# AdaLN-conditioned mixture of experts: half 1's router logits from raw channels, a new load order at the start, one store on another queue

**Trace summary.** The page is one execution under the profiler, slowest core; times in us unless marked ns, Lnnn a source line. Parts: engine busy times, 40 slices in busy tenths (PEclk is TensorE's granted clock), DMA queues, the critical chain, the costliest instruction groups (busy, mean ns, idle before and its releaser), DMA issues.

```text
span 286.2 us, 4459 instructions
## 1 busy us (share of the span) xinstructions
PE 280.4 (98%) x1264; PEld 232.4 (81%) x1264; DVE 167.9 (59%) x261; ACT 112.4 (39%) x219; POOL 108.8 (38%) x75
## 2 busy tenths in 40 slices
PE   7999999999999999999999999999999999999995
PEld 7788888788888888888888888888888888888883
DVE  1778555866555456665545566655545666555553
ACT  2768542444443223444432234444322344443230
POOL 2000494443443344433424444334334443343340
PEclk9999999999999999999999999999999999999999
DMA  4621589543244444433244444423444443432204
GB/s 119 217 77 59 165 281 228 135 127 103 84 101 101 126 128 128 128 96 111 68 119 119 128 128 127 113 88 94 107 111 128 128 128 97 115 98 56 73 0 147
DMA packets 17696, 33.55 MB, mean 117 GB/s; under 512 B 2746, under 2 KB 8378, under 8 KB 17692
## 3 DMA queue, kind: packets, MB, share of 16 engines
q1 hardware_dynamic: 17644, 33.37, 41.9%
q0 software_dynamic: 48, 0.13, 0.2%
HBM read 32.18 MB, written 1.31 MB: 117 GB/s over the span
## 4 chain that ended last, share of the span: by engine, by line
PE 94%; DMA 2%; DVE 1%; issue 1%; ACT 0%; DVEq 0%; ACTq 0%; POOLq 0%
PE gate_ps L649 10%; PE acc L651 10%; PE gate_ps L651 10%; PE acc L649 10%; PE gate_ps L650 10%; PE acc L650 10%; PE up_ps L649 10%; PE up_ps L651 10%; PE up_ps L650 10%; PE acc L661 1%; DMA gathered<-in_cond_w,table_row 1%; DMA itok_sb<-in_itok 1%; PE acc L735 0%; PE acc L734 0%; PE acc L687 0%
## 5 line engine op out<-in xcount | busy, mean ns | idle before, releaser
L313 POOL TENSOR_TENSOR inter<-inter,route_bc 128x512 f32<-128x512 f32 x64 | 103.9, 1625 | 163.3 <-DVE inter L511 132.1
L517 DVE TENSOR_TENSOR inter_lo<-inter,inter_hi 128x512 fp32r<-128x512 f32 x64 | 74.5, 1167 | 0.2 <-ACT inter_hi L366 0.2
L352 ACT ACTIVATE dp_hi<-dp_raw 128x256 fp32r<-128x256 f32 x32 | 13.3, 419 | 150.8 <-PE acc L651 150.8
L502 DVE TENSOR_TENSOR dp_lo<-dp_raw,dp_hi 128x256 fp32r<-128x256 f32 x32 | 14.9, 468 | 92.2 <-ACT dp_hi L352 92.2
L649 PE MATMUL gate_ps<-h_hi,gu_hi 128*128 128x512 f32 x128 | 50.1, 391 | 0.2 <-DVE gu_lo L496 0.2
L511 DVE TENSOR_TENSOR inter<-silu_sb,up_ps 128x512 f32<-128x512 f32 x64 | 44.0, 687 | 10.6 <-ACT silu_sb L359 5.3
L649 PE MATMUL up_ps<-h_hi,gu_hi 128*128 128x512 f32 x128 | 49.9, 390 | 0.0
L650 PE MATMUL gate_ps<-h_lo,gu_hi 128*128 128x512 f32 x128 | 49.8, 389 | 0.0
L651 PE MATMUL gate_ps<-h_hi,gu_lo 128*128 128x512 f32 x128 | 49.8, 389 | 0.0
L651 PE MATMUL up_ps<-h_hi,gu_lo 128*128 128x512 f32 x128 | 49.8, 389 | 0.0
L650 PE MATMUL up_ps<-h_lo,gu_hi 128*128 128x512 f32 x128 | 49.8, 389 | 0.0
(11 more groups left out here) (79 smaller groups left out, 199.8 us busy)
## 6 DMA issues: line engine op xcount, KB each, us to landing
route_bc<-routing_dram SPq DMA_DIRECT2D x60, 256.0 KB, 3.8
gu_raw<-in_gu_w SPq DMA_DIRECT2D x32, 256.0 KB, 3.9
dp_raw<-in_dp_w SPq DMA_DIRECT2D x32, 128.0 KB, 2.0
x_sb<-in_x SPq DMA_DIRECT2D x2, 512.0 KB, 3.4
route_bc<-routing_dram SPq DMA_DIRECT2D x8, 128.0 KB, 2.9
xt_sb<-in_x_t SPq DMA_DIRECT2D x1, 1024.0 KB, 8.2
out_t<-out_sb SPq DMA_DIRECT2D x3, 256.0 KB, 2.1
routing_dram<-route_t SPq DMA_DIRECT2D x2, 130.0 KB
```

The lines of the kernel that those rows point to most:

```text
L313: pool.tensor_tensor(inter[:, j, :], inter[:, j, :], route_bc[:, s, half * HALF:(half + 1) * HALF], ALU.mult).then_inc(weighted, 1)
L352: act.activation(dp_hi[:, s, :], dp_raw[:, s, :], ACT.Copy).then_inc(dp_hi_ready, 1)
L502: dve.tensor_tensor(dp_lo[:, s, :], dp_raw[:, s, :], dp_hi[:, s, :].bitcast(f32), ALU.subtract).then_inc(dp_ready, 1)
L517: dve.tensor_tensor(inter_lo[:, j, :], inter[:, j, :], inter_hi[:, j, :].bitcast(f32), ALU.subtract).then_inc(inter_ready, 1)
```

**Starting point.**

| what | value |
|---|---|
| time, median of 3 (lowest, highest) | 287.82 us (287.46, 287.97) |
| the profiled execution: its own time, span | 287.74 us, 286.2 us |
| TensorE busy | 280.4 us (98%) |
| VectorE, ScalarE, GpSimd busy | 59%, 39%, 38% |
| granted TensorE clock, mean | 1.00 |
| chain that ended last: TensorE's share | 94% |
| TensorE's idle time from 24 to 275 us | 0.18 us |

**Reference program.**

```python
h = jnp.einsum('bct,bcd->bdt', x, weights[conditions])      # (32, 32, 256): 1024 tokens of 256
logits = h @ gate_w.T                                       # 64 experts
topv, topi = jax.lax.top_k(logits, 8)
W = zeros((N, 64)).at[arange(N)[:, None], topi].set(softmax(topv))
gate, up = split(jnp.einsum('nh,eih->nei', h, gu_w))        # 64 inner each
inter_w = silu(gate) * up * W[:, :, None]
out = jnp.einsum('nei,ehi->nh', inter_w, dp_w)
sh_inter = silu(h @ sh_gate_w.T) * (h @ sh_up_w.T)
out = out + sigmoid(h @ sh_gate1_w.T) * (sh_inter @ sh_down_w.T)
return x + out
```

**Change tried.** The first half's logits are made in another order: `x_t` of that half is loaded first and multiplied by the router matrix before the condition weights are there (`score_channels`), ScalarE copies the result out, and four small matmuls with `diag` give the logits with tokens already on partitions. `x` is loaded behind the gather's issue, the expert weights once the first half of `x` has landed. The diagonal blocks are placed in groups of two, two and four instead of four and four. There are 12 warm-up matmuls for 16. ScalarE and VectorE split the expert weights `gu` behind all splits of `h`, VectorE makes the first half's shifts before the second weight slot's low part, the shared expert's splits move from iteration 1 to the last one, and the last store is issued by ScalarE.

```diff
-WARM_UP = 16
+WARM_UP = 12
 ...
+        PLACED = [slice(0, 2), slice(2, 4), slice(4, 8)]
 ...
+            load_xt(0)
+            sp.wait_ge(gather_issued, 1)
             load_x(0)
-            sp.wait_ge(gather_issued, 1)
             load_x(1)
+            sp.wait_ge(x_in[0], 16)
             load_gu(0, 0)
             load_gu(1, 1)
 ...
-            sp.dma_start(xt_sb[:, :, :], x_t.rearrange("(k p) n -> p k n", p=128)).then_inc(xt_in, 16)
+            load_xt(1)
 ...
-            for n, (half, k, cols) in enumerate(PIECES):
+            for n, (half, k, cols) in enumerate(PIECES[:-1]):
 ...
-            for half in range(2):
+            for g in PLACED:
                 for j in range(2, 4):
-                    place_block(act.copy, half, j).then_inc(diag_act_ready, 1)
+                    place_block(act.copy, g, j).then_inc(diag_act_ready, 1)
+            act.wait_ge(mixed_ps_ready, 1)
+            act.activation(mixed[:, :, :], up_ps[:, 0, 0:4 * LOGITS].rearrange("p (b e) -> p b e", b=4), ACT.Copy
+                           ).then_inc(mixed_ready, 1)
 ...
             h_split(0)
+            h_split(1)
             split_gu(0, 0, True)
-            h_split(1)
             split_gu(0, 1, True)
-            logit_t_copy(0)
             shared_split_gu()
-            logit_t_copy(1)
+            logit_t_copy()
 ...
             for j in range(SLOTS):
                 slot(PAIRS // 2 - 1, j, end=True)
+                if j < 2:
+                    shared_inter_split(j)
 ...
+            half, k, cols = PIECES[-1]
+            act.wait_ge(out_ready, len(PIECES))
+            act.dma_start(out_t[k * 128:k * 128 + 128, cols], out_sb[:, k, cols]).then_inc(stored, 16)
 ...
@@ vector @@
             h_split(0)
+            h_split(1)
             split_gu(0, 0)
-            h_split(1)
+            router_shift(0)
             split_gu(0, 1)
             shared_split_gu()
-            router_shift(0)
 ...
@@ tensor @@
+            def score_channels():
+
+                pe.wait_ge(rw_in, 16)
+                pe.wait_ge(xt_in[0], 16)
+                for b in range(4):
+                    for k in range(KC):
+                        mm = pe.matmul(up_ps[:, 0, b * LOGITS:(b + 1) * LOGITS], xt_sb[:, k, b * 128:b * 128 + 128],
+                                       rw_raw[:, k, :], start=k == 0, stop=k == KC - 1)
+                mm.then_inc(mixed_ps_ready, 1)
+
+            def logits_of_mixed():
+
+                pe.wait_ge(mixed_ready, 1)
+                pe.wait_ge(h_ready, 2)
+                for b in range(4):
+                    mm = pe.matmul(acc[:, 2, b * LOGITS:(b + 1) * LOGITS], diag[:, b, :], mixed[:, b, :],
+                                   start=True, stop=True)
+                mm.then_inc(logits_ready, 1)
 ...
-            condition(0)
-            condition(1)
+            score_channels()
+            condition(0, False)
+            condition(1, True)
+            condition(2, True)
+            logits_of_mixed()
             pe.wait_ge(rw_ready, 1)
-            logits(0)
-            logits(1)
-            logits_transpose(0)
+            logits()
             pe.wait_ge(gu_ready, 1)
             product(0, 0, 0, gate_ps, gate_done)
-            logits_transpose(1)
+            logits_transpose()
             product(0, 0, 1, up_ps, up_done)
```

More of the change, by code:

```diff
@@ L89, in adaln_moe_kernel @@
         rw_raw = sb("rw_raw", [128, KC, LOGITS])
+        mixed = sb("mixed", [128, GROUPS // 2, LOGITS])
         rw_hi = sb("rw_hi", [128, KC, LOGITS], f32r)
@@ L97, in adaln_moe_kernel @@
         route = sb("route", [128, BLOCKS, EXPERTS + 1])
-        logit_t = sb("logit_t", [LOGITS, TOKENS])
+        logit_t = sb("logit_t", [LOGITS, HALF])
         route_t = sb("route_t", [EXPERTS + 1, TOKENS])
@@ L124, in adaln_moe_kernel @@
         rw_in = sem("rw_in")
-        xt_in = sem("xt_in")
+        xt_in = [sem(f"xt_in{h}") for h in range(2)]
+        mixed_ps_ready = sem("mixed_ps_ready")
+        mixed_ready = sem("mixed_ready")
         gu_in = [sem(f"gu_in{s}") for s in range(2)]
@@ L184, in adaln_moe_kernel, with place_block @@
         block = ctx.enter_context(nc.Block())
-        def place_block(copy, half, j):
-            rows, g = slice(32 * j, 32 * j + 32), slice(4 * half, 4 * half + 4)
+        PLACED = [slice(0, 2), slice(2, 4), slice(4, 8)]
+        def place_block(copy, g, j):
+            rows = slice(32 * j, 32 * j + 32)
             out = diag[rows, g, rows].rearrange("c g (q d) -> c g q d", q=QUARTERS)
@@ L210, in load_dp, with load_xt @@
                              ).then_inc(dp_in[s], 16)
+            def load_xt(half):
+                n = slice(half * HALF, (half + 1) * HALF)
+                sp.dma_start(xt_sb[:, :, n], x_t[:, n].rearrange("(k p) n -> p k n", p=128)).then_inc(xt_in[half], 16)
+            load_xt(0)
+            sp.wait_ge(gather_issued, 1)
             load_x(0)
-            sp.wait_ge(gather_issued, 1)
             load_x(1)
+            sp.wait_ge(x_in[0], 16)
             load_gu(0, 0)
@@ L374, in h_split, with logit_t_copy @@
                                    ).then_inc(h_hi_ready, 1)
[L376 to L379, removed]
+            def logit_t_copy():
+                act.wait_ge(logit_t_ps_ready, 1)
+                act.activation(logit_t[:, :], acc[0:LOGITS, 1, :], ACT.Copy).then_inc(logit_t_ready, 1)
             def route_t_copy(half):
@@ L449, in _ @@
                 slot(1, j, first=True)
-            for half in range(2):
-                shared_inter_split(half)
             with act.Fori(2, PAIRS // 2 - 1) as i:
@@ L477, in _ @@
             dve.wait_ge(turned_ready, 1)
-            for half in range(2):
+            for g in PLACED:
                 for j in range(2):
-                    place_block(dve.tensor_copy, half, j).then_inc(diag_ready, 1)
+                    place_block(dve.tensor_copy, g, j).then_inc(diag_ready, 1)
             dve.wait_ge(rw_hi_ready, 1)
@@ L633, in _ @@
                 slot(PAIRS // 2 - 1, j, end=True)
+                if j < 2:
+                    shared_inter_split(j)
             for j in range(SLOTS - LAG, SLOTS):
                 inter_split(PAIRS // 2 - 1, j)
-            dve.wait_ge(xt_in, 16)
+            for half in range(2):
+                dve.wait_ge(xt_in[half], 16)
             for half, k, cols in PIECES:
@@ L651, in passes, with condition @@
                 return pe.matmul(out, w_lo, m_hi, start=False, stop=stop)
-            def condition(half):
+            def condition(placed, done):
+                pe.wait_ge(diag_ready, 2 * placed + 2)
+                pe.wait_ge(diag_act_ready, 2 * placed + 2)
+                g = PLACED[placed]
+                half = g.start // 4
                 pe.wait_ge(x_in[half], 16)
-                pe.wait_ge(diag_ready, 2 * half + 2)
-                pe.wait_ge(diag_act_ready, 2 * half + 2)
                 for k in range(KC):
-                    for g in range(GROUPS // 2):
-                        gg = half * (GROUPS // 2) + g
-                        mm = pe.matmul(acc[:, 2 * k + half, g * 128:g * 128 + 128],
+                    for gg in range(g.start, g.stop):
+                        at = (gg - 4 * half) * 128
+                        mm = pe.matmul(acc[:, 2 * k + half, at:at + 128],
@@ L662, in condition @@
                                        x_sb[:, gg, k * 128:k * 128 + 128], diag[:, gg, :], start=True, stop=True)
-                    mm.then_inc(h_ps_ready, 1)
-            def logits(half):
+                    if done:
+                        mm.then_inc(h_ps_ready, 1)
+            def score_channels():
[6 more added lines that the diff above has]
+                mm.then_inc(mixed_ps_ready, 1)
@@ L667, in logits @@
+            def logits_of_mixed():
[5 more added lines that the diff above has]
+                mm.then_inc(logits_ready, 1)
+            def logits():
                 for k in range(KC):
-                    pe.wait_ge(h_ready, 2 * half + k + 1)
-                    n = slice(half * HALF, (half + 1) * HALF)
@@ L670, in logits, with logits_transpose @@
-                    mm = passes(acc[0:LOGITS, half, :], rw_hi[:, k, :], rw_lo[:, k, :], h_hi[:, k, n], h_lo[:, k, n],
-                                k == 0, k == KC - 1)
+                    pe.wait_ge(h_ready, 2 + k + 1)
+                    mm = passes(acc[0:LOGITS, 1, :], rw_hi[:, k, :], rw_lo[:, k, :], h_hi[:, k, HALF:TOKENS],
+                                h_lo[:, k, HALF:TOKENS], k == 0, k == KC - 1)
                 mm.then_inc(logit_t_ps_ready, 1)
-            def logits_transpose(half):
-                pe.wait_ge(logit_t_ready, half + 1)
+            def logits_transpose():
+                pe.wait_ge(logit_t_ready, 1)
@@ L677, in logits_transpose @@
                 for b in range(4):
-                    n = slice((4 * half + b) * 128, (4 * half + b + 1) * 128)
-                    mm = pe.transpose(acc[:, 2 + half, b * LOGITS:(b + 1) * LOGITS], logit_t[:, n],
```

(1 more changed line is left out.)

**After the run.** About level: a run takes 0.27% less time than it did.

| what | before | changed |
|---|---|---|
| time in the comparison, median (lowest to highest) | 287.46 us (287.31 to 289.24), 13 runs | 286.83 us (286.72 to 287.42), 13 runs |
| ratio, 95% interval | | 0.9973 (0.9964 to 0.9982) |
| the profiled execution: its own time, span | 287.74 us, 286.2 us | 286.89 us, 285.4 us |
| TensorE busy | 280.4 us (98%) | 280.4 us (98%) |
| granted TensorE clock, mean | 1.00 | 1.00 |

What follows compares the result with a forecast made beforehand. The prediction took TensorE to bound the kernel. It kept 0.45 us from the start and added 0.05 us from the last store: 287.82 - 0.5 = 287.3 us, with 286.8 to 287.9 us to hold it 8 times in 10.

Steps and rivals of the forecast that it cites:

- it idles 0.18 us between 24 and 275 us: TensorE's idle time mid-kernel; claimed only bringing expert products forward at the start or shortening the tail can show.
- moving the shared splits gives nothing: Shared expert's splits moved on ScalarE and VectorE: claimed no gain in time.
- The start: Up to the first gate product: TensorE claimed to reach it about 0.65 us earlier, 0.45 us of it kept.
- `x` landing late: Before conditioning: x, issued at 5.4 us behind the gather's issue, takes 3.4 us; 0.3 us claimed lost.
- the channel scores cost nothing: Ahead of conditioning: channel scores claimed to fall in the wait for the gather, at no cost.
- the four matmuls against `diag`: Behind conditioning on TensorE: four small float32 matmuls added, estimated at 0.5 to 0.9 us.
- The third product's wait: Third gate product, at 21.46 us, waits for the first gating, let move forward only 0.3 to 0.4 us.
- The tail: End of the kernel: the last store's issue overlapping SyncE's claimed to give 0.05 us more.
- even chances of faster and no change: Whole kernel: faster by over 0.2% given 0.43, within 0.2% 0.43, slower by over 0.2% 0.14.

**Why the prediction was half right.**

**The main cause.** The kernel gained 0.27% (ratio 0.9973) because TensorE reaches the same expert products earlier, 0.36 us in the traces, and keeps that lead only since the shared expert's two splits no longer stand ahead of the low part of `gu`. With the splits put back into the changed kernel the ratio to the kernel before was 0.9994 (0.9985 to 1.0002), most of the gain gone; its trace shows 0.30 us lost at one product near 53 us. With the splits moved and nothing else, the ratio was 0.9996 (0.9982 to 1.0009): neither part alone is clear of the noise, both together are. With the splits put back and doubled the kernel took 288.73 us, 1.70 us more than the changed kernel on the same chip, and its trace shows 1.70 us lost at the same product. Between the two traced executions, 0.85 us apart, the gain is 0.36 us at the start, 0.40 us in the middle and 0.09 us behind the last product. The middle part was not forecast.

**The step that failed: "it idles 0.18 us between 24 and 275 us, so only what brings its expert products forward at the start, or shortens the tail, can show", and from it "moving the shared splits gives nothing".** The 0.18 us was one gap, and behind it stood 0.44 us lost at that gate product near 53 us (the step, below). A product's row lasts 0.39 us and the next starts 0.23 us behind it, so the first 0.16 us of a product's lateness are not idle time, and the product behind it came 0.10 us late as well. With the splits put back once into the changed kernel, 0.30 us were lost and no idle time was written. The chain of waits of the kernel before had the whole path in the open (silu, shared split, gating, low part of `gu`, at 50.88 to 53.56 us): the shared splits stood on it, and the prediction had priced them at nothing.

**What the step needs.** In the traced execution of the kernel before, two things made the low part of `gu` 0.21 us late. The splits hold 1.29 us of VectorE's queue. And `dp_lo` took 0.94 us instead of 0.43, while GpSimd was multiplying until 50.63 us, since its routing rows had come only at 48.08 us. With only the splits moved, and with only half of `x_t` loaded there, the step was gone from either trace (254.74 and 254.69 us from the start of the shared expert's first product to that of the last product of all, for 255.12). That the whole `x_t` load makes the rows late is not shown: with only the splits moved the load was whole too, and GpSimd went on at 46.58 us without waiting for rows. The Trainium skill, "Trainium Architecture — The Big Picture", section "What this means for kernel authors", says that VectorE and GpSimd share a port pair under an exclusive lock; the 0.94 us beside GpSimd's work, and 0.43 us without it, agree, though no run here isolates it. In the changed kernel halved `x_t` alone isn't enough, since TensorE is there 0.26 us sooner (product due at 53.05 us for 53.31) while the low part ends as late (53.12 us for 53.08).

**The start, forecast 0.45 us, measured 0.36: right in mechanism, its terms mis-sized.** The prediction had conditioning start at 8.85 us for 8.58, by `x` landing late. It started at 8.97 us in one trace, right behind the channel scores on TensorE, with `x` landed by 8.71, and at 9.25 us in another, where `x` landed near 9.13. The prediction had the channel scores cost nothing. In the changed kernel's first trace they cost 0.13 us: conditioning began 0.26 us behind the landing of `x`, and with 8 warm-ups, where TensorE stood waiting for `x`, 0.13 us behind it. From conditioning's end to the first product it reckoned with a saving of about 0.9 us (0.65 us of lead after a 0.26 us later end); it was 0.75 (2.32 us from the first matmul behind conditioning to the gate product, for 3.07), since the four matmuls against `diag` took 0.88 us, the top of the estimate of 0.5 to 0.9.

**The third product's wait, forecast to take back 0.2 us: it took nothing.** The first gating began at 19.88 us for 20.63, since the routing's shift ran 0.8 us earlier and ScalarE's exponentials and table load with it. The third gate product kept its 0.34 us. The prediction had counted VectorE as full and let the gating move by 0.3 to 0.4 us. Nor did the product wait for the gating in the kernel before: it started 0.35 us behind the start of the four routing transposes there and 0.36 us behind it in the changed kernel, whether the gating had ended 0.11 or 0.56 us earlier.

**The tail, forecast 0.05 us: 0.09** (3.62 us behind the last product's start, for 3.71). All five traces with the last store on ScalarE's queue have 3.62 to 3.64 us there, and the traces of the kernel before and of that with only the splits moved, with the store on SyncE's queue, 3.71 us each. No run changed the store alone.

**The sum.** Forecast 0.5 us and even chances of faster and no change; measured 0.63 us between the medians and 0.85 us between the two traced executions, to which the parts here belong. The start came out 0.1 us less, the middle's 0.4 us was missing and the tail gave 0.04 us more. That the measured 286.83 us still lay in the range is in part luck, since the first miss offset some of the second.

**What stays open.** How often the kernel before has the step. Of its 29 times on one chip 13 lie from 287.29 to 287.45 us and 16 from 287.68 to 288.64 us, with none between. The traced execution, 287.74 us, is like the upper group, and without its 0.44 us it would be in the lower one; so the lower group may lack the step, but none of it was traced. The kernel with only the splits moved also has times up to 288.4 us, so the step is not the whole spread. Its ratio of 0.9996 (0.9982 to 1.0009) leaves open whether the median of the kernel before holds the step's 0.38 us. In the changed kernel the times bear the splits' cost out: 0.9994 (0.9985 to 1.0002) with the splits put back and 0.9973 (0.9964 to 0.9982) without barely part, and a second comparison without, 0.9980 (0.9968 to 0.9992), overlaps the former, but 19 of the changed kernel's 25 times lie below 287.17 us, the lowest with the splits put back.

**What to carry to other kernels.**

Don't judge a pipelined engine by its idle time. Take the distance between the starts of its rows and look for the places where it exceeds the steady spacing; then follow the chain of waits through each of them, whatever the busy share is. Work that is off the path on average (a split that could be done at any time) costs time in the one slot where the other engines' queues are tight: 1.29 us of splits cost 0.30 us here, and once that slack was used up another 1.4 us cost all of 1.4 us. So put it where the margin is largest, and see to it that a change that makes the bottleneck engine earlier doesn't eat a margin elsewhere.

**What the runs showed of the hardware.**

- With 8 warm-up matmuls TensorE was idle for 1.34 us ahead of conditioning. The granted clock fell to 0.50, 1.2 GHz, and stayed there until near 12 us; conditioning took 5.42 us for 3.79, and this execution 288.35 us (median of six 289.0 us). In the second trace of the changed kernel an idle time of 1.19 us at the same place left the clock at 1.00, but behind 24 warm-up records for 16, so the runs don't show which of the two made the difference. The Trainium skill, "TensorE: Matmul & The Clock Gate", section "Part 1: The HAM clock gate (the "warmup" mystery)", says that the throttled state is the default and that activity releases it; the fall behind the longer idle time agrees.
- The granted clock reads 1.00 from the start of the span, yet in the changed kernel's first trace the 24 warm-up records took 0.22 us each on average (1.70 to 6.95 us) and conditioning's 0.12 us each. The faster pace came at a different point in each execution of the changed kernel: the same 24 records ended in time for the scores to start at 6.95 us in one trace and at 6.16 us in another. The wait that this leaves ahead of conditioning runs from nothing to 1.19 us.
- An expert product behind a wait or behind a set of transposes was followed by a second, smaller delay: 0.31 to 0.33 us to the next start instead of 0.23, at each such place (behind the logits' matmuls, where nothing stood between, it stayed at 0.23).
- The kernel with only `x_t` halved had 0.43 us less between the shared expert's first product and the last product of all in its trace and was no faster: the times of its 12 runs stood 1.74 to 1.83 us above their spans, those of all other kernels 1.47 to 1.61 us.
